# Opening the banks of the expert sums with the first real product instead of a product of zeros

## The edit

The product of zeros that opened a bank in front of chunk 0 of each `expert` unit is gone. The first real product of chunk 0, which writes only the first half of the bank, carries the start flag; the second half, first written by chunk 1, is written without one. `v_open` still waits until the bank is free.

```diff
-def accumulate(pe, out, terms, stop=False):
+def accumulate(pe, out, terms, start=False, stop=False):
 
     for j, (lh, ll, rh, rl) in enumerate(terms):
-        pe.matmul(out, lh, rh, start=False, stop=False)
+        pe.matmul(out, lh, rh, start=(start and j == 0), stop=False)
         pe.matmul(out, lh, rl, start=False, stop=False)
         last = pe.matmul(out, ll, rh, start=False, stop=(stop and j == len(terms) - 1))
     return last
...
                             if k == 0:
-
-                                pe.matmul(v_open(pe, b, ("out", h), part), zeros[:, 0:P], zeros[:], start=True, stop=False)
+                                v_open(pe, b, ("out", h), part)
                             accumulate(pe, out[:, bass.ts(t % 2, C)], [(hid_hi[:, m, bass.ts(t, P)], hid_lo[:, m, bass.ts(t, P)], down_hi[:, m, :], down_lo[:, m, :])
-                                                                       for m in some])
+                                                                       for m in some], start=(k == 0))
```

## What the kernel has to compute

```python
def _L1_ffn_ref(x, gate, corr_bias, w1, w2, fc1_w, fc2_w, up_w, down_w):
    ...
    lat = xf @ fc1_w.T
    xs = lat[tok]
    out = jnp.zeros_like(xs)
    for e in range(E):
        he = relu2(xs @ w1[e].T) @ w2[e].T
        out = jnp.where((sorted_eid == e)[:, None], he, out)
    out = out * scores_sorted[:, None]
    comb = jnp.zeros((N, LATENT), out.dtype).at[tok].add(out)
    routed = comb @ fc2_w.T * SCALE
    shared = relu2(xf @ up_w.T) @ down_w.T
    return (routed + shared).reshape(Bv, Sv, D)
```

## Where the time went without the edit

| what | before |
|---|---|
| median of 3 runs | 1964.7 us (1962.83 to 1964.92) |
| profiled execution: its own time | 1966.72 us |
| profiled execution: span | 1964.7 us |
| TensorE matmuls busy | 1859.0 us (95%), 11756 |
| TensorE weight loads busy | 1624.5 us (83%) |
| VectorE busy | 1356.2 us (69%) |
| ScalarE busy | 871.3 us (44%) |
| GpSimd busy | 864.8 us (44%) |
| mean granted TensorE clock | 0.985 |

### Its profile

How to read it: one execution, slowest core, us unless ns; L and a number is a source line. 1 busy time by engine, 2 the same in 40 slices (tenths; PEclk the granted TensorE clock), 3 DMA queues, 4 the chain that set the end, 5 groups by cost and what they waited for, 6 DMA issues and landing times.

```text
span 1964.7 us, 35539 instructions
## 1 busy us (share of the span) xinstructions
PE 1859.0 (95%) x11756; PEld 1624.5 (83%) x11756; DVE 1356.2 (69%) x3205; ACT 871.3 (44%) x1623; POOL 864.8 (44%) x1165
## 2 busy tenths in 40 slices
PE   7999998599999989999999999999999999999996
PEld 6888887388989978788888788878878878878885
DVE  5788888644444556886886786876876886786664
ACT  4455554433333414445444445345455445444443
POOL 4267787531111142453454354354265265255054
PEclk9999999799999989999999999999999999999998
DMA  4111322332222331112212211221121112111011
GB/s 156 65 65 64 101 71 87 109 108 86 85 85 85 120 82 47 62 44 66 65 44 61 59 56 45 48 82 45 44 81 50 44 45 87 39 49 55 12 44 65
DMA packets 81655, 133.04 MB, mean 68 GB/s; under 512 B 11344, under 2 KB 62160, under 8 KB 81392
## 3 DMA queue, kind: packets, MB, share of 16 engines
q1 hardware_dynamic: 72000, 104.96, 15.9%
q0 software_dynamic: 9520, 26.36, 5.5%
HBM read 105.57 MB, written 25.72 MB: 67 GB/s over the span
## 4 chain that ended last, share of the span: by engine, by line
PE 61%; DVE 7%; issue 5%; POOL 3%; ACT 3%; DMA 1%; POOLq 0%; DVEq 0%; ACTq 0%
PE c_ps L118 10%; PE c_ps L120 9%; PE c_ps L119 9%; PE b_ps L118 5%; PE b_ps L120 5%; PE b_ps L119 5%; PE c_ps L133 3%; PE c_ps L134 3%; PE c_ps L135 3%; PE c_ps L2052 2%; PE c_ps L2113 2%; PE c_ps L2115 2%; PE c_ps L2114 2%; POOL c_pool_tmp L97 1%; ACT b_win_raw L1636 1%
## 5 line engine op out<-in xcount | busy, mean ns | idle before, releaser
L1573 POOL TENSOR_TENSOR c_place<-c_shared_place,c_place 128x512 fp32r<-128x512 f32 x256 | 324.9, 1294 | 197.0 <-ACT c_place L1752 114.1
L1564 POOL DMA_INDIRECT c_gathered<-expert_results,c_slots x112 | 112.6, 1005 | 324.8 <-DVE c_pre L1804 301.3
L1963 DVE SCALAR_TENSOR_TENSOR c_shared_place<-c_ps,c_shared_place 128x512 f32<-128x512 f32 x256 | 170.6, 684 | 57.6 <-ACT c_shared_place L1744 57.5
L118 PE MATMUL c_ps<-c_place 128*128 128x256 f32 (+1 forms) x520 | 149.1, 287 | 10.4 <-DVE c_place L1876 6.7
L1752 ACT ACTIVATE c_place<-c_shared_place 128x512 fp32r<-128x512 f32 x128 | 80.3, 630 | 173.6 <-DVE c_shared_place L1963 172.5
L133 PE MATMUL c_ps<-c_downT_hi,c_place 128*128 128x256 f32 x512 | 151.9, 297 | 2.3 <-POOL c_place L1573 2.3
L120 PE MATMUL c_ps<-c_place 128*128 128x256 f32 (+1 forms) x520 | 147.9, 284 | 0.0
L119 PE MATMUL c_ps<-c_place 128*128 128x256 f32 (+1 forms) x520 | 147.9, 284 | 0.0
L1064 POOL DMA_INDIRECT b_xs<-x_rows,expert_tokens x56 | 58.1, 1037 | 198.8 <-PE b_ps L1252 177.1
L134 PE MATMUL c_ps<-c_downT_lo,c_place 128*128 128x256 f32 x512 | 145.1, 283 | 0.0
L135 PE MATMUL c_ps<-c_downT_hi,c_place 128*128 128x256 f32 x512 | 144.9, 283 | 0.0
(11 more groups left out here) (421 smaller groups left out, 6140.2 us busy)
## 6 DMA issues: line engine op xcount, KB each, us to landing
c_x2T<-score_rows SPq DMA_DIRECT2D x64, 512.0 KB, 5.4
b_win_raw<-xT SPq DMA_DIRECT2D x8, 1024.0 KB, 6.5
a_x_rows<-x SPq DMA_DIRECT2D x8, 1024.0 KB, 5.5
x_rows<-a_x SPq DMA_DIRECT2D x8, 1024.0 KB, 4.5
c_pre<-x_rows SPq DMA_DIRECT2D x8, 1024.0 KB, 5.5
out<-b_win_raw SPq DMA_DIRECT2D x16, 512.0 KB, 3.1
b_win_raw<-w_in SPq DMA_DIRECT2D x7, 1024.0 KB
b_wout_raw<-w_out SPq DMA_DIRECT2D x7, 1024.0 KB, 5.9
```

The source lines that it names most:

```text
L118: pe.matmul(out, lh, rh, start=(j == 0), stop=False)
L1564: pool.indirect_dma_start(rows[:, a, :], None, d["ys"], bass.IndirectOffsetOnAxis(ap=slots[:, a, t:t + 1], axis=0), bounds_check=TRASH + P ...
L1573: pool.tensor_tensor(hid_lo[:, place, :], square[:, place % RING, :], f32(hid_hi[:, place, :]), ALU.subtract).then_inc(hid_split, 1)
L1963: v.scalar_tensor_tensor(square[:, place % RING, :], ps[:, s_bank(unit, k - lag), :], 0.0, factor, ALU.max, ALU.mult).then_inc(s_free, 1)
```

## Expected

The prediction took TensorE's queue to bound the expert stretch: 7.0 us for 32 products of zeros less 1.5 us lost to waits for GpSimd gives 5.5 us saved, so 1959.2 us, range 1956.0 to 1963.0.

## Timing with the edit

New time over old: 0.9979, so close to no change.

| what | before | after |
|---|---|---|
| median of 19 runs each | 1964.56 us (1961.33 to 1966.63) | 1959.79 us (1957.38 to 1961.49) |
| span of the profiled execution | 1964.7 us | 1958.2 us |
| TensorE matmuls busy | 1859.0 us, 11756 | 1852.3 us, 11724 |
| from the first turn of the scores (`scoreT`) to the end | 1148.6 us | 1144.4 us |

The ratio is 0.9979, with a 95% interval of 0.9973 to 0.9985: 2.9 to 5.3 us off 1964.6. The last row is a ruler that the rest of this study uses: the first turn of the scores lies shortly before the first bank opening (at 816.1 us before, at 813.8 us after), so everything that the change touches lies behind it. It gives 4.2 us, from one profiled execution of each kernel. The other 2.3 us of the two spans arose in stages whose instructions are the same in both kernels.

The account below looks back on a forecast made before the run.

Parts of the forecast that it names:

- TensorE sets the pace in the expert stretch: Last stage's expert stretch: TensorE busy 20.00 of 20.00 us, VectorE 16.70, GpSimd 11.37; what leaves TensorE's queue should leave the time.
- One product is worth 0.22 us of queue: Each product of zeros priced by distance between starts, 0.58 us with zeros against 0.36 without; 32 make 7.0 us at most.
- The first opening of a pass gains nothing: Two chunks later TensorE waits for GpSimd's split; the saved 0.22 us returns as longer wait, 7 times, 1.5 us lost.
- The other three openings of a pass: Only TensorE's own queue lies in front of them, so their saving stays and carries through the following attention stretch.
- The total: Whole kernel: 5.5 us saved, 1959.2 us; chance 0.74 of faster by over 0.2%, 0.22 of within 0.2%.
- The way to the other side: TensorE idles longer at waits and gets a lower clock; 1 us per pass gives about 1967 us; slower by over 0.2%: 0.04.

## Looking back

### Why the prediction came close, and which step failed

The main cause of the measured 4.8 us: 32 short products of zeros left the queue of TensorE, which sets the pace, and 16 of them, those that opened the bank of the second expert unit of each half (a pass has four such openings, two in each half), gave their whole place in the queue back. 16 x 0.22 = 3.5 us by the distance between starts. The other 16, in front of the first unit of each half, gave next to nothing, as TensorE then waited longer for another engine a few us later. With the zeros left in the second units alone the kernel took 1964.6 us, as before, and the kernel without any was 3.6 us shorter than it in the stretch that holds all openings. The gain by the shift of equal products between two traces is 3.7 to 3.9 us, and by that stretch 4.0 to 4.2 us, with all 32 removed or with these 16 alone. The interval of the medians is 2.9 to 5.3 us.

- **TensorE sets the pace in the expert stretch, busy 20.00 of 20.00 us.** Right in the main: taking 32 products away took 4.2 us off the part of the run that holds all openings, and adding 32 made it 5.4 us longer (1971.3 us in all). But the 20.00 us were read in the one pass without waits in this stretch; in the third pass TensorE idled 0.67 us of 20 before the change and 0.81 us after it.
- **One product is worth 0.22 us of queue, not its 0.39 us of record.** Right. Behind an opening that keeps its gain, the same product starts 0.21 to 0.24 us earlier against its partner than ahead of it. Judged by busy time the change would have been worth 12 us; matmul busy did fall by only 6.7 us.
- **The first opening of a pass gains nothing, as a wait for GpSimd's split of the hidden values follows two chunks later.** Right, and in all eight passes, not seven: from ahead of the first opening to ahead of the second the shift changed by -0.02 to +0.03 us in each, so 1.8 us have to be taken off and not 1.5. The seven waits counted before were eight less one that the lowered clock of the second pass had swallowed. In the third pass the wait grew from 0.34 to 0.48 us, by 0.14 and not 0.22: this opening stood behind a wait of its own, and there the removed product gave back only 0.12 us to begin with.
- **"The other three openings of a pass lie where nothing but TensorE's own queue is in front."** This step failed. It holds for two, those of the second units. In the second half, four chunks behind the first unit's opening (the third of the pass), the next unit's first expert product needs a bank that VectorE frees, and VectorE comes late from a layer norm. Before, that wait was 0.04 us long in the third pass, too short to be noticed, but it shows that VectorE had nothing to spare: after, it was 0.26 us. In the six middle passes the whole 0.22 us went this way, in the first and the last 0.12 us. With the zeros taken out of the first units alone the kernel took 1964.6 us, the time of before; with them taken out of the second units alone the stretch was as short as with all gone (1144.6 against 1144.4 us). With VectorE's norm moved behind that unit, the zeros were worth 0.44 us in each second half in place of 0.21 to 0.33. The right sum of this model is 3.5 us for the second units and 2 x 0.1 us for the third opening of the first and last pass, 3.7 us and not 5.5; 5.5 lies just outside the measured interval.
- **The total.** 1959.2 us was said and 1959.8 measured, and 1959.8 lies inside 1956.0 to 1963.0. That is closer than the model deserves, and in part luck: the count was 1.8 us too high, and the time came out 1.1 us above the count that the runs support. The stretch lost 4.2 us, 0.5 more than the 3.7 counted; two traces with the same TensorE work differed by 0.8 us in it, so this rest may be scatter, and no run explains it. What is left to 4.8 us is within the interval of the medians.
- **The way to the other side, a lower granted clock after longer waits.** It did not come. The mean granted clock was 0.984 against 0.985. It was the kernel before whose clock fell, in its second pass: 0.50, the lower of the two levels (1.2 GHz of 2.4), in 977.2 to 980.2 us, after a wait of 1.50 us for ScalarE at 975.4; the kernel after waited 1.48 us there and kept 1.00. Before, then after:

```profile
977.20:980.20 3.00, 2.81 (x11) 2.01 (x11) 2.26 (x4) 2.97 (x7) 3.00 (x3) 0.50 0.82 324
```

```profile
962.00:979.00 17.00, 13.84 (x74) 10.98 (x73) 12.78 (x26) 10.92 (x21) 13.44 (x22) 1.00 0.35 126
```

Nor does this fall explain any of the gain. Behind it the kernel before was late by up to 0.46 us more, but it then met no wait where it otherwise has 0.34 us for GpSimd and 0.33 us for VectorE, and ahead of the second opening of that pass the shift was what it had been ahead of the first (it changed by -0.02 us).

That the real product can open the bank alone, although it writes only half of it, rests on what the Trainium skill says under "The four PSUM rules" in "PSUM — Partial Sum Buffer": the flag clears the has-written bits over the whole bank, and a product without the flag overwrites where the bit is clear. No run here shows those bits.

### What to carry to other kernels

An engine that is 95% busy still meets waits, and a wait that is close to zero is the one to look for: it can mean that another engine arrives just in time, and then what is saved ahead of it is lost there. And a window of 20 us that shows no wait at all may be the exception: look at the same stretch of another pass. So follow every saved piece from where it arises to the next semaphore that another engine sets, in every half and part of the loop, and ask how early that engine was, not how long the wait is. The Trainium skill's "Perfetto Trace Analysis", "Optimization Strategy", says that a gap that comes back in a regular way on the engine that should be saturated can mean too few buffers; the trace agrees in part: the gap of 0.26 us comes back at the same product of the second halves, where a bank of a ring of four is not yet free. Reordering VectorE's work removed it; more banks were not tried. To see gains of a tenth of a microsecond, set the starts of the same instruction in two traces side by side, rather than the totals.

### What the runs showed of the hardware

- The same instructions ahead of the change ended anywhere between 811.1 and 816.1 us in seven profiled executions, a spread as large as the whole effect. A comparison of two spans would have said 6.5 us.
- VectorE's layer norm, which makes it late for the third opening of a pass (the first unit of the second half), is itself held up by GpSimd. Two of its operations on four elements per partition took 1.27 and 1.26 us where the one between took 0.15 us. VectorE, then GpSimd, in the third pass after the change:

```profile
1166.89 1.27 DVE L148 TENSOR_TENSOR c_tmp<-c_stats 128x4 f32<-128x4 f32 x1
1168.09 0.15 DVE L149 TENSOR_TENSOR c_shift<-c_stats 128x4 f32<-128x4 f32 x1
1168.16 1.26 DVE L150 SCALAR_TENSOR_TENSOR c_tmp<-c_stats 128x4 f32<-128x4 f32 x1
1169.45 0.16 DVE L97 SCALAR_TENSOR_TENSOR c_tmp<-c_tmp 128x4 f32<-128x4 f32 x1
```

```profile
1164.12 5.27 POOL L1573 TENSOR_TENSOR c_place<-c_shared_place,c_place 128x512 fp32r<-128x512 f32 x4 [3.11 <-ACT c_place L1749]
```

GpSimd's row is four splits that end at 1169.39, and the second long operation ends at 1169.42; from there on VectorE's operations take 0.16 us. With the norm moved, the three operations took 0.15 to 0.16 us, and the first two of line 97, which then ran beside two of GpSimd's splits, 1.21 us each. The Trainium skill's "SBUF — State Buffer", "Summary: rules for kernel authors", says that when VectorE has two SBUF inputs while GpSimd's operation reads SBUF, the second one to issue is blocked until the first has ended; this trace agrees: the first long operation ends 0.02 us behind GpSimd's third split (1168.16 and 1168.14), the second 0.03 us behind the fourth. By an estimate from these durations (1.27 + 1.26 - 2 x 0.15) about 2.2 us of the layer norm's 5.1 us is this, and it adds to VectorE's delay. Whether the third opening would keep its gain without it was not tried.
